# Two opening tiles in place of four in both gated layers of a four-layer model

## The diff under test

Blocks become M 2|4|4|4 and F 2|3|3|3, so F has four blocks instead of three. In both layers tiles 2 and 3 become units. The opening block is one pair, and its down stage has two inner tiles instead of four. The token sums move into this only pair (`x_sums`, `x_second`, the first two `x_rest`) and its down stage (`x_third`, `x_rest` 3, `x_fourth`, `x_rest` 4). GpSimd does both weight sums (`prepare` 2 and 3) ahead of the first `split_lo`.

```diff
@@ -99,8 +99,8 @@
 
 def plan():
 
-    blocks = [Block("M", 0, 4, False), Block("M", 4, 3, False), Block("M", 7, 3, False), Block("M", 10, 4, True),
-              Block("F", 0, 4, False), Block("F", 4, 3, False), Block("F", 7, 4, True),
+    blocks = [Block("M", 0, 2, False), Block("M", 2, 4, False), Block("M", 6, 4, False), Block("M", 10, 4, True),
+              Block("F", 0, 2, False), Block("F", 2, 3, False), Block("F", 5, 3, False), Block("F", 8, 3, True),
               Block("A", 0, 0, True, attention=True),
               Block("E", 0, 8, True)]
     groups, downs, norms, scales, splits = 0, 0, NT, 0, 0
@@ -182,13 +182,13 @@
 
 def sevens(layer, tile):
 
-    return layer in "MF" and tile >= 4
+    return layer in "MF" and tile >= 2
 
 
 def seven_use(layer, tile):
 
     slot = tile % 2
-    return tile // 2 - 2 if layer == "M" else 5 + tile // 2 - 2
+    return tile // 2 - 1 if layer == "M" else 6 + tile // 2 - 1
 
 
 def build_program(nc, t):
@@ -689,15 +689,10 @@
                 for p in range(b.straight // 2 if b.gated else 0):
                     if p == 0 and b.pending is not None and b.pending.layer == "SSD":
                         mix_rest()
-                    if p == 1:
-                        prepare(b.layer, 4)
-                        prepare(b.layer, 5)
-                        for i in range(2):
-                            split_lo(b, i)
-                    for s in range(2):
-                        following = heir(b.layer, b.first + 2 * p + s)
-                        if following is not None and not sevens(*following):
-                            rest_of(*following)
+                    prepare(b.layer, 2)
+                    prepare(b.layer, 3)
+                    for i in range(2):
+                        split_lo(b, i)
                 if b.seven:
                     for i in range(2, 6):
                         split_lo(b, i)
@@ -712,12 +707,13 @@
                         rest_of(*own)
                         prepare(*heir(b.layer, b.units[-1].tile + 1))
                 elif not b.attention:
+                    if b.opening:
+                        rest_of(b.layer, 2)
                     for i in range(2, 4) if b.opening else ():
                         split_lo(b, i)
                     if b.opening:
-                        rest_of(b.layer, 4)
-                        rest_of(b.layer, 5)
-                        prepare(b.layer, 6)
+                        rest_of(b.layer, 3)
+                        prepare(b.layer, 4)
 
 
         @block.scalar
@@ -979,7 +975,7 @@
                 else:
                     copy(xs_hi[i - 1][:, :, :], part[i - 1][:, :, :], f"xs_hi_done{i}")
 
-            def pair(b, p, following, pending=None, last_pair=False):
+            def pair(b, p, pending):
 
                 g = b.group0 + 4 * p
                 ssd = pending is not None and pending.layer == "SSD"
@@ -999,23 +995,16 @@
                 if ssd:
                     act.wait_ge(S["x_added"], NT)
                     copy(a_hi[:, :, :], mix[:, :, :], "mixhl_hi")
-                if b.opening and p == 1:
-                    for i in range(1, 4):
-                        sum_hi(b, i)
                 last = g + 2
                 activate(b, last, 0)
-                if last_pair:
-                    for i in range(2):
-                        split_hi(b, i)
-                if following[0] is not None:
-                    act.wait_ge(S["up_mm"], last + 1)
-                    hi_up(*following[0])
-                    hi_sums(*following[0])
+                for i in range(2):
+                    split_hi(b, i)
+                sum_hi(b, 1)
+                act.wait_ge(S["up_mm"], last + 1)
+                hi_up(b.layer, 2)
+                hi_sums(b.layer, 2)
+                sum_hi(b, 2)
                 activate(b, last + 1, 1)
-                if following[1] is not None:
-                    wait(act, "up_mm", last + 2)
-                    hi_up(*following[1])
-                    hi_sums(*following[1])
 
             def expert_up(b, pending):
 
@@ -1101,9 +1090,7 @@
             for b in blocks:
                 pending = b.pending
                 for p in range(b.straight // 2 if b.gated else 0):
-                    heirs = [heir(b.layer, b.first + 2 * p + s) for s in range(2)]
-                    pair(b, p, [n if not sevens(*n) else None for n in heirs],
-                         pending if p == 0 else None, last_pair=p == b.straight // 2 - 1)
+                    pair(b, p, pending)
                 if b.moe:
                     expert_up(b, pending)
                 for u in b.units:
@@ -1126,6 +1113,10 @@
                 if b.opening:
                     for i in range(2, 4):
                         split_hi(b, i)
+                    sum_hi(b, 3)
+                    act.wait_ge(S["up_mm"], b.group1)
+                    hi_up(b.layer, 3)
+                    hi_sums(b.layer, 3)
                     sum_hi(b, 4)
                 if b.moe:
                     act.wait_ge(S["route_done"], 1)
@@ -1145,10 +1136,6 @@
                     normalize_half(b, 0)
                     for tile in range(4):
                         evac_hi(b.norm0 + tile, tile, 6 + tile % 2)
-                if b.opening:
-                    for tile in (4, 5):
-                        hi_up(b.layer, tile)
-                        hi_sums(b.layer, tile)
 
 
         @block.vector
@@ -1500,11 +1487,15 @@
 
             def x_sums(b):
 
-                one, two, other = quarters(part[0][:, :, :]), quarters(part[1][:, :, :]), quarters(rest[0][:, :, :])
+                one, other = quarters(part[0][:, :, :]), quarters(rest[0][:, :, :])
                 dve.wait_ge(S["xT_lo_done"], b.norm0)
                 dve.tensor_tensor(one, f32(halves(xT_hi, 0, 1)), f32(halves(xT_hi, 0, 0)), ALU.subtract)
                 link(dve.tensor_tensor(other, f32(halves(xT_lo, 0, 1)), f32(halves(xT_lo, 0, 0)), ALU.subtract))
                 dve.tensor_tensor(one, one, other, ALU.add).then_inc(S["xs_sum1"], 1)
+
+            def x_second(b):
+
+                one, two = quarters(part[0][:, :, :]), quarters(part[1][:, :, :])
                 wait(dve, "xs_sum1", 1 + (b.layer == "F"))
                 link(dve.tensor_tensor(two, f32(halves(xT_hi, 1, 1)), one, ALU.subtract))
                 dve.tensor_tensor(two, two, f32(halves(xT_lo, 1, 1)), ALU.add).then_inc(S["xs_sum2"], 1)
@@ -1536,24 +1527,18 @@
                     dve.tensor_tensor(xs_lo[i - 1][:, :, :], part[i - 1][:, :, :], f32(xs_hi[i - 1][:, :, :]),
                                       ALU.subtract).then_inc(S[f"xs_lo_done{i}"], 1)
 
-            def pair(b, p, pending=None):
+            def pair(b, p, pending):
                 g = b.group0 + 4 * p
-                if b.opening and p == 1:
-                    x_sums(b)
                 product(b, g, 0, 2 * p, 0)
-                if b.opening and p == 1:
-                    x_third(b)
-                if pending is not None:
-                    evac_pending(pending)
+                evac_pending(pending)
                 product(b, g + 1, 1, 2 * p + 1, 0)
-                if b.opening and p == 1:
-                    x_rest(b, 1)
-                    x_rest(b, 2)
                 lo_down(b, p)
+                x_sums(b)
                 product(b, g + 2, 0, 2 * p, 1)
-                if b.opening and p == 1:
-                    x_rest(b, 3)
+                x_second(b)
+                x_rest(b, 1)
                 product(b, g + 3, 1, 2 * p + 1, 1)
+                x_rest(b, 2)
 
             def expert_up(b, pending):
 
@@ -1681,7 +1666,7 @@
                     expert_up(b, b.pending)
                     return
                 for p in range(b.straight // 2):
-                    pair(b, p, b.pending if p == 0 else None)
+                    pair(b, p, b.pending)
                 for u in b.units:
                     unit(b, u)
 
@@ -1700,9 +1685,12 @@
                     for tile in range(NT):
                         down_mid(b, tile, tile % 2)
                         if tile == 0:
+                            x_third(b)
+                        if tile == 3:
+                            x_rest(b, 3)
+                        if tile == 5:
                             x_fourth(b)
-                        if tile == 3:
-                            x_rest(b, 4)
+                    x_rest(b, 4)
                 elif not b.final:
                     for tile in range(NT):
                         down_mid(b, tile, tile % 2)
@@ -2015,13 +2003,13 @@
             def fourth(b, u):
 
                 pe.wait_ge(S["c22_done"], u.index + 1)
-                if u.tile == 4:
+                if u.tile == 2:
                     wait(pe, "xs_lo_done4", 1 + (b.layer == "F"))
                 seven(u, 4)
 
             def unit(b, u, former):
 
-                opening = u.tile == 4
+                opening = u.tile == 2
                 layers = 1 + (b.layer == "F")
```

## What the kernel has to compute

```python
# layer M, after the state-space mixer
h2 = rmsnorm(h, ln2_w)
mlp = silu(h2 @ gate_w.T) * (h2 @ up_w.T) @ down_w.T
return res + mlp
...
# layer F
up = jnp.einsum('td,fd->tf', xf, W_up)
gate = jax.nn.silu(jnp.einsum('td,fd->tf', xf, W_gate))
h = gate * up
y = jnp.einsum('tf,df->td', h, W_down)
...
x = _layernorm(x + ...)   # after each layer
```

## Baseline

| | before |
|---|---|
| median of 3 runs | 722.31 us (722.28 to 722.5) |
| profiled execution, its own time | 722.16 us |
| span of its trace | 720.4 us |
| mean granted clock of TensorE | 0.994 |
| TensorE busy | 697.7 us, 97% of the span |
| VectorE busy | 430.9 us, 60% |
| GpSimd busy | 328.0 us, 46% |
| ScalarE busy | 296.5 us, 41% |
| chain that ended last | 89% TensorE, 8% VectorE |
| VectorE at work in 195 to 215 us (opening of M) | 19.86 of 20 us |
| VectorE at work in 415 to 435 us (opening of F) | 19.86 of 20 us |

### Its profile

How to read it: one execution, slowest core, us unless ns; L and a number is a source line. 1 busy time by engine, 2 the same in 40 slices (tenths; PEclk the granted TensorE clock), 3 DMA queues, 4 the chain that set the end, 5 groups by cost and what they waited for, 6 DMA issues and landing times.

```text
span 720.4 us, 8496 instructions
## 1 busy us (share of the span) xinstructions
PE 697.7 (97%) x3090; PEld 553.6 (77%) x3090; DVE 430.9 (60%) x790; ACT 296.5 (41%) x500; POOL 328.0 (46%) x271
## 2 busy tenths in 40 slices
PE   5999999999999999999999999999999999999993
PEld 4778447777878888888888888888888887888882
DVE  6788716997597342443456399343446775264666
ACT  4324256744243443524525343352453346533022
POOL 1110338862887566674560296578354103615000
PEclk9999999999999999999999999999999999999997
DMA  9997002000200210202110100220112000210002
GB/s 323 369 249 185 0 5 84 1 1 1 88 29 30 73 59 30 88 23 76 64 51 9 58 30 29 72 91 29 30 33 100 30 1 30 65 53 0 1 37 81
DMA packets 17177, 46.99 MB, mean 65 GB/s; under 512 B 2288, under 2 KB 2544, under 8 KB 16112
## 3 DMA queue, kind: packets, MB, share of 16 engines
q1 hardware_dynamic: 16272, 40.16, 16.0%
q0 software_dynamic: 864, 6.29, 4.2%
HBM read 44.35 MB, written 2.10 MB: 64 GB/s over the span
## 4 chain that ended last, share of the span: by engine, by line
PE 89%; DVE 8%; issue 1%; ACT 1%; DMA 0%; ACTq 0%; SPq 0%; DVEq 0%
PE bank L1722 26%; PE bank L1724 26%; PE bank L1723 26%; PE bank L1806 4%; PE bank L1744 2%; DVE rest L1506 1%; DVE wd_lo L1477 1%; PE bank L1831 1%; PE bank L1857 1%; PE bank L1855 1%; DVE xs_lo L1536 1%; PE bank L1863 1%; DVE hT L1468 1%; PE bank L1780 1%; PE bank L1773 1%
## 5 line engine op out<-in xcount | busy, mean ns | idle before, releaser
L1722 PE MATMUL bank<-xT_hi,up_hi 128*128 128x512 f32 x390 | 155.2, 398 | 8.8 <-DVE xT_lo L1252 8.0
L1724 PE MATMUL bank<-xT_hi,up_lo 128*128 128x512 f32 x390 | 152.9, 392 | 0.0
L1723 PE MATMUL bank<-xT_lo,up_hi 128*128 128x512 f32 x390 | 152.9, 392 | 0.0
L527 POOL TENSOR_TENSOR up_lo<-raw,up_hi 128x1024 fp32r<-128x1024 f32 (+1 forms) x35 | 75.3, 2159 | 153.3 <-ACT up_hi L726 153.3
L1722 PEld LDWEIGHTS bank<-xT_hi,up_hi 128*128 128x128 f32 x390 | 73.7, 189 | 26.5 <-DVE up_lo L1245 7.9
L1724 PEld LDWEIGHTS bank<-xT_hi,up_lo 128*128 128x128 f32 x390 | 73.8, 189 | 16.0
L1723 PEld LDWEIGHTS bank<-xT_lo,up_hi 128*128 128x128 f32 x390 | 73.8, 189 | 15.9 <-issue 0.5
L640 POOL TENSOR_TENSOR h_lo<-hT,h_hi 128x1024 fp32r<-128x1024 f32 (+3 forms) x38 | 67.5, 1804 | 26.1 <-ACT h_hi L726 26.1
L1722 PE MATMUL bank<-wd_hi,h_hi 128*128 128x512 f32 x200 | 78.4, 392 | 0.1
L1724 PE MATMUL bank<-wd_hi,h_lo 128*128 128x512 f32 x200 | 78.0, 390 | 0.0
L1723 PE MATMUL bank<-wd_lo,h_hi 128*128 128x512 f32 x200 | 78.0, 390 | 0.0
(11 more groups left out here) (245 smaller groups left out, 1441.8 us busy)
## 6 DMA issues: line engine op xcount, KB each, us to landing
raw<-in_up_M SPq DMA_DIRECT2D x14, 512.0 KB, 3.3
wps<-in_wp POOLq DMA_DIRECT2D x6, 1024.0 KB, 11.4
raw<-in_up_F SPq DMA_DIRECT2D x11, 512.0 KB, 3.2
raw<-in_down_M SPq DMA_DIRECT2D x6, 512.0 KB, 3.4
raw<-in_w_in SPq DMA_DIRECT2D x5, 512.0 KB, 10.0
raw<-in_down_F SPq DMA_DIRECT2D x5, 512.0 KB, 3.5
raw<-in_up_E SPq DMA_DIRECT2D x10, 256.0 KB, 2.6
x_f<-in_xT SPq DMA_DIRECT2D x4, 512.0 KB, 7.9
```

Source lines behind the costliest of these rows:

```text
L527: pool.tensor_tensor(dst, src, hi.bitcast(F32), ALU.subtract).then_inc(S[f"w_lo{slot}"], 1)
L1722: pe.matmul(out, s_hi, m_hi, start=first, stop=False, skip_group_check=onto)
L1723: pe.matmul(out, s_hi, m_lo, start=False, stop=False, skip_group_check=onto)
L1724: return pe.matmul(out, s_lo, m_hi, start=False, stop=last, skip_group_check=onto)
```

## Measured

New time over old: 1.0423, so slower.

| | before | after |
|---|---|---|
| median | 722.40 us (722.28 to 723.13) | 752.12 us (751.30 to 757.03) |
| ratio | | 1.0423 (95% interval 1.0377 to 1.0469) |
| profiled execution, its own time | 722.16 us | 751.30 us |
| span of its trace | 720.4 us | 749.6 us |
| mean granted clock of TensorE | 0.994 | 0.979 |

The change costs 29.7 us. M is 21.9 us longer, F 8.1 us; M starts 0.9 us earlier, and the attention and expert layers take the same time.

The account below looks back on a forecast made before the run. The prediction took TensorE to bound the kernel, with VectorE close behind in both openings. Its terms, 722.3 - 5.5 + 20 + 6, summed to 742.8 us; it forecast 742 us, between 731 and 750.

Parts of the forecast that it names:

- Four tiles as units take 5.5 us off TensorE: In M and F, four tiles change from plain tiles of 48 matmuls to units of 42, saving TensorE 5.5 us.
- VectorE needs 37 us where TensorE offers 22.1: Both openings: 15 large instructions and nine small ones ahead of the seventh addition take 37 us against 22.1, 15 us late.
- GpSimd begins the first split_lo about 10 us late, and M's first unit starts about 20 us late: M's opening: a_lo and eight weight-sum instructions delay the down stage about 10 us, the first unit about 20 us.
- F loses 6 us: F's opening: late additions hold back down tile 5, then the second unit and the fourth product, costing 6 us.
- 722.3 - 5.5 + 20 + 6: Whole kernel: the time before, less the units' saving, plus M's and F's delays, gives 742.8 us.
- The rival that the prediction named: Both openings: without GpSimd's large instructions VectorE's run at 1.2 to 1.7 us, waits about 4, total 720.8; faster: chance 0.06.

## Review

### Why the prediction was wrong: the direction and the main terms held, the range ended 2 us too low

The main cause of the slowdown is that VectorE's token sums lost the TensorE work that covered them. With seven of their eleven large instructions left out of each opening the changed kernel took 731.08 instead of 752.12 us, while the same omission in the kernel before changed almost nothing (722.40 against 722.51 us; 1.4 us in the two layers by the traces). GpSimd's order comes second. With `a_lo` alone put behind the weight sums the changed kernel took 747.44 us. On top of these lighter sums it counts for more: the same move gave 727.29 us, and holding the weight sums back from the normalizations as well 721.66 us, about the 722.51 us of before (721.45 to 726.17). So of the 29.7 us the lighter sums gave back 21.0 and GpSimd's order another 9.4.

The prediction said 742 us, between 731 and 750; measured were 752.12 us. Point by point:

- *Four tiles as units take 5.5 us off TensorE.* Right in kind, somewhat too large. With the low halves left out on both sides F took 174.8 us in the new plan and 175.0 us in the old one, and 2.1 us were lost at its end, so two units in place of two plain tiles gave 2.3 us. M, with `a_lo` later and the weight sums held back as well, took 223.3 against 223.8 us with a wait of 1.8 us left in its opening, which gives about the same. That is about 4.6 us for four tiles.
- *VectorE needs 37 us where TensorE offers 22.1.* Measured in M, from the product after which the sums start (178.3 us) to the seventh addition (219.1 us), are 41 us with about 6 us of idling: 35 us of work. Right. The 15 large instructions took 29.8 us of it; at the 1.22 us that one takes in F while GpSimd is idle they would be 18.3 us (an estimate), so some 11 us are GpSimd's interference. No run took that away alone.
- *GpSimd begins the first split_lo about 10 us late, and M's first unit starts about 20 us late.* The down stage began 9.1 us after the pair's end, the unit 19.9 us late. VectorE idled 5.9 us in between, where 5 had been forecast. The size and the two paths are right, but partly by luck. `a_lo` took 9.1 us where 6 had been forecast, and the eight weight sums 8.7 us where 13.5 had, since the last of them ran at 0.72 us while VectorE was idle; and 3.9 of VectorE's 5.9 us of idling came by way of ScalarE, which waited for a weight sum. On TensorE's side the 19.9 us are 15.6 us of waits and mostly half-speed matmuls for the rest; these stand ahead of the last wait and cost little of their own, as the unit began with VectorE's seventh addition.
- *F loses 6 us.* This term was too small. The down stage took 18.05 instead of 11.07 us, and the first block of units 47.3 where an undisturbed one took 45.5: 8.8 us, of which 5.0 us were waits in the down stage, 2.0 us its slow matmuls and 1.5 us a wait in the first unit. The down tile 5 waited 3.59 us for an addition as forecast; the wait inside the first unit was ScalarE's (1.52 us), behind the rounding of the fourth sum, and not at the fourth product.
- *What no step had.* First, the clock behind M's last wait. It was granted at 0.59 to 0.84 in the windows from 190 to 220 us and at 0.70 from 220 to 230; from 219.9 to 226.0 us a matmul followed the last after 0.43 instead of 0.23 us. M's first block of units took 63.5 instead of 60.6 us, 2.9 us more, after all waits were over. Second, the ends of the layers. M's last block took 2.2 us longer because GpSimd, with its early weight sums of F, slowed the normalization: with these sums held back (in the kernel with lighter sums) the block took 62.4 us as before the change. F's end cost about 2.1 us more. There the small instructions of the normalization took 0.16 us, so it is not the same cause; a last block of three tiles has less matmul work beside the same normalization than one of four, which fits but was not tested.

The failed step is thus the sum, "722.3 - 5.5 + 20 + 6": F's term was 8.8 and not 6, and terms of 2.9 us (clock behind M's waits) and 4.3 us (ends of the layers) were missing, 10 us together, against 0.9 us that M started earlier. The rival that the prediction named, waits of only 4 us once GpSimd's large instructions lie elsewhere, did not come about: in M's opening GpSimd was at work for 9.2 to 9.8 of every 10 us from 190 to 220 us.

What stays open: the price of the half clock was read from traces and not tested by itself. In the three kernels of the new plan with lighter sums the expert layer took 1.6 us more than before; the traces show matmuls 0.43 us apart for about 3.5 us there, behind a stretch of small matmuls that every kernel has, and nothing shows why the clock fell in these executions and not in the others. A difference of 1 to 2 us between two kernels can thus be the clock alone.

### What to carry to other kernels

Work that is free beside a long stage has a cover that can be counted: add up the helper engine's instructions in order, set them against the matmuls of the same stretch, and do it again whenever a plan shortens that stretch. Fewer matmuls (here some 5 us) are worth nothing if they were the cover of a once-per-layer preparation. Changing the order of a late helper mostly moves the wait to the next engine in line; taking work out, or keeping it away from a short dependent chain, moves the time.

### What the runs showed of the hardware

- A wait of 8.9 us cost more than itself. After it matmuls of 512 columns started every 0.43 us (the lower of the two clock levels, 1.2 GHz) until 202.0 us, then every 0.23 us. The slow pace came back from 209.3 to 212.4 us, six fast matmuls after the wait of 1.82 us, and from 219.9 to 226.0 us, behind the one of 4.86 us; in F it lasted from 444.4 to 447.9 us, behind the one of 3.59 us. After waits of 1.40 and 1.52 us in F the pace stayed fast; with `a_lo` put later the last of these was 1.75 us long, and the pace was slow from 453.6 to 456.6 us. A wait was not needed either: in the kernel before with seven of the eleven sum instructions left out, the pace was slow from 51.7 to 55.1 us with TensorE busy all through, and the granted clock from 40 to 60 us was 0.91. The last change of pace in M:

```profile
220.92 0.63 PE L1712 MATMUL bank<-xT_hi,up_lo 128*128 128x512 f32 x1
221.35 0.63 PE L1710 MATMUL bank<-xT_hi,up_hi 128*128 128x512 f32 x1
...
226.01 0.39 PE L1712 MATMUL bank<-xT_hi,up_lo 128*128 128x512 f32 x1
226.24 0.40 PE L1710 MATMUL bank<-xT_hi,up_hi 128*128 128x512 f32 x1
```

The Trainium skill, in "TensorE: Matmul & The Clock Gate", Part 1, gives 426.7 ns from start to start for 512 columns at 1.2 GHz. The trace agrees: 0.43 us.

- VectorE and GpSimd slowed each other's instructions, the small ones by the most in proportion. Beside GpSimd's 128x256 sums (0.73 us) five of ten of VectorE's 128x4 instructions took 0.57 to 0.70 instead of 0.16 us; beside larger ones of GpSimd a VectorE instruction of 1.22 us took up to 3.42 us. In M's opening after the change VectorE's `rest` starts at 203.45 us, GpSimd's `ux_lo` ends at 205.22, and `rest` ends 1.09 us later, at 206.31. Additions with an operand in PSUM kept their 0.69 us. Holding the sums until the small ones were through, at M's start and at its end, gave 5.6 us.

The Trainium skill, in "SBUF — State Buffer", section "SBUF: two separate sides", describes the port pair that the two engines share as an exclusive lock and not a split of bandwidth: where VectorE reads two inputs from SBUF and GpSimd reads SBUF too, the one that starts first holds it for the whole instruction. The trace agrees: of the 2.86 us of that `rest`, which has two such inputs, 1.77 us pass until GpSimd's instruction ends, and the 1.09 us left are near the 1.22 us that it takes alone.
